# The last two steps' tokens computed with all eight experts behind the recurrence, instead of being sorted

## What was changed

The tokens of the last two steps, 62 and 63, are no longer ranked, scattered, sorted and loaded back. Their 128 rows each are multiplied by the matrices of all eight experts: 16 units of six matmuls, one unit in each of the steps 65 to 80, in two PSUM banks in turn. ScalarE writes an expert's bias into the bank ahead of each unit; VectorE takes from each unit the rows whose expert it is (`copy_predicated`), and then applies weight and residual; ScalarE issues the two plain stores. The expert biases, spread over all partitions, are one more load (1 MB), into two buffers of x that are free by then. Tables and rounds end at step 62, and there are 69 tiles instead of 71. For the last 24 tiles (from tile 45 on) ScalarE writes the bias into the bank as well, and the product has six matmuls instead of seven. The transposes take turns in two banks instead of three, and twelve result buffers are used instead of eight. The diff without the declarations of its semaphores:

```diff
 RW = 2 * D + 16
-NT = NTOK // P + E - 1
+OWN = 2
+TS = T - OWN
+NT = TS + E - 1
...
-ENDS = (4, 8, 12, 16, 20, 24, 28, 32, 36, 40, 44, 48, 52, 56, 60, 62, 64)
-TABLES = (12, 20, 28, 36, 44, 52, 56, 62, 64)
+ENDS = (4, 8, 12, 16, 20, 24, 28, 32, 36, 40, 44, 48, 52, 56, 60, 62)
+TABLES = (12, 20, 28, 36, 44, 52, 56, 62)
...
-PART_A = {12: 14, 62: 63, 64: 65}
-PART_B = {12: 15, 62: 63, 64: 65}
-PART_C = {12: 15, 62: 63, 64: 66}
-PART_D = {12: 16, 62: 63, 64: 66}
-COPY = {12: 17, 62: 64, 64: 67}
-COUNT_ON = {12: 18, 52: 56, 62: 64}
+PART_A = {12: 14, 62: 63}
+PART_B = {12: 15, 62: 63}
+PART_C = {12: 15, 62: 63}
+PART_D = {12: 16, 62: 64}
+COPY = {12: 17, 62: 65}
+COUNT_ON = {12: 18, 52: 56}
...
+NOWN = OWN * E
+OWN_AT = {T + 1 + i: i for i in range(NOWN)}
...
+SEEDED_TILE = FIRST[FINAL - 1]
...
 RB = 14
-RO = 8
+RO = 12
...
-def rnn_moe_kernel(nc, xT, x, cT, Wx, WhR, b2, b_all, weT, be, out):
+def rnn_moe_kernel(nc, xT, x, cT, Wx, WhR, b2, b_all, weT, be2_in, be_all, out):
...
         h0 = sb("h0", [P, KC, P])
-        xg = [sb(f"xg{i}", [P, KC, GW]) for i in range(XR)]
+        xgs = sb("xgs", [P, XR * KC * GW])
+        xg = [xgs[:, i * KC * GW:(i + 1) * KC * GW].rearrange("p (k n) -> p k n", k=KC) for i in range(XR)]
+        be = xgs[:, KC * GW:KC * GW + E * D]
...
         hl = sb("hl", [P, KC, P], F32R)
+        own_hi = [sb(f"own_hi{m}", [P, KC, P], F32R) for m in range(OWN)]
+        own_lo = [sb(f"own_lo{m}", [P, KC, P], F32R) for m in range(OWN)]
+        own_oh = sb("own_oh", [P, OWN, E])
+        own_w = sb("own_w", [P, OWN])
+        own_y = whr[:, :, 0:D]
+        own_out = wx
...
+        def parts_of_h(t):
+            return (hh, hl) if t < TS else (own_hi[t - TS], own_lo[t - TS])
+        own_bank = [acc[T % NA][:, 0:D], hTp[1][:, 0:D]]
...
-        turned, turned_before = banks([tTp], [tTp, hTp[0], hTp[1]], T + 2)
+        turned, turned_before = banks([tTp], [tTp, hTp[0]], T + 2)
...
             load_group(2)
-            sp.dma_start(be2, be).then_inc(be_in, 16)
+            sp.dma_start(be2, be2_in).then_inc(be_in, 16)
...
                     load_rows(t // GS + 3)
+                if t == 57:
+                    sp.wait_ge(xlo_ready, 29)
+                    sp.dma_start(be[:, :], be_all).then_inc(be_all_in, 16)
...
                         while landed < TABLES[j]:
-                            sp.wait_ge(scat[landed // GS % NU], (landed // GS // NU + 1) * (16 * GS))
+                            rows_in = min(GS, TS - landed)
+                            sp.wait_ge(scat[landed // GS % NU], landed // GS // NU * (16 * GS) + 16 * rows_in)
...
                     act.wait_ge(tr_ready, KC * t + k + 1)
-                    nc.scalar.copy(hh[:, k, :], hTp[k][:, 0:P]).then_inc(hi_ready, 1)
+                    nc.scalar.copy(parts_of_h(t)[0][:, k, :], hTp[k][:, 0:P]).then_inc(hi_ready, 1)
...
+            def seed_tile(q, at):
+                if q == SEEDED_TILE:
+                    act.wait_ge(be_all_in, 16)
+                act.wait_ge(t_o, made_before[q] + 1)
+                nc.scalar.copy(made[q][:, 0:D], be[:, bass.ds(at, D)]).then_inc(t_seeded, 1)
+            def seed_own(i):
+                e = i % E
+                if i == 0:
+                    act.wait_ge(be_all_in, 16)
+                    act.wait_ge(lg_ready, T)
+                elif i == 1:
+                    act.wait_ge(own_begun, 1)
+                else:
+                    act.wait_ge(own_taken, i - 1)
+                nc.scalar.copy(own_bank[i % 2], be[:, e * D:(e + 1) * D]).then_inc(own_seeded, 1)
             x_high(1)
+            matrix_at = []
...
                 if t == T:
-                    exps(CHOOSE[T])
+                    act.wait_ge(d_ready, len(ENDS) + 1)
+                    nc.scalar.activation(ex[:, TS:T, :], below[:, TS:T, :], ACT.Exp).then_inc(e_ready, 1)
+                if q is not None and q >= SEEDED_TILE:
+                    if q in FIRST:
+                        j = ROUND_OF[q]
+                        act.wait_ge(tab_ready, j + 1)
+                        matrix_at = entries(act, 1, j, 0, FIRST[j + 1] - FIRST[j], (E - 1) * D)
+                    seed_tile(q, matrix_at[q - FIRST[ROUND_OF[q]]])
+                if t + 1 in OWN_AT:
+                    seed_own(OWN_AT[t + 1])
+            for m in range(OWN):
+                act.wait_ge(own_ready, m + 1)
+                act.dma_start(out[:, TS + m, :], own_out[:, m, :]).then_inc(own_stored, 16)
+            act.wait_ge(own_stored, 16 * OWN)
...
                     dve.wait_ge(hi_ready, KC * t + k + 1)
-                    V.tensor_tensor(hl[:, k, :], hTp[k][:, 0:P], hh[:, k, :].bitcast(F32), ALU.subtract).then_inc(lo_ready, 1)
+                    hi, lo = parts_of_h(t)
+                    V.tensor_tensor(lo[:, k, :], hTp[k][:, 0:P], hi[:, k, :].bitcast(F32), ALU.subtract).then_inc(lo_ready, 1)
...
+            def choose_own():
+                n = slice(TS, T)
+                def over_e(a):
+                    return a[:, n].rearrange("p (s o) -> p s o", o=1).to_broadcast([P, OWN, E])
+                dve.wait_ge(lg_ready, T)
+                step(V.reduce_max(top[:, n], logit[:, n, :], AX.X))
+                V.tensor_tensor(below[:, n, :], logit[:, n, :], over_e(top), ALU.subtract).then_inc(d_ready, 1)
+                dve.wait_ge(d_ready, len(ENDS) + 1)
+                step(V.scalar_tensor_tensor(out=at_top[:, n, :], in0=below[:, n, :], scalar=0.0,
+                                            in1=e_less[:, 0:OWN, :], op0=ALU.is_ge, op1=ALU.mult))
+                step(V.tensor_reduce(choice[:, n], at_top[:, n, :], AX.X, ALU.min))
+                V.tensor_tensor(own_oh[:, :, :], e_less[:, 0:OWN, :], over_e(choice), ALU.is_equal).then_inc(own_oh_ready, 1)
+            def weigh_own():
+                dve.wait_ge(e_ready, len(ENDS) + 1)
+                step(V.reduce_sum(ex_sum[:, TS:T], ex[:, TS:T, :], AX.X))
+                V.reciprocal(own_w[:, :], ex_sum[:, TS:T]).then_inc(own_w_ready, 1)
+            def take_own(i):
+                m, e = divmod(i, E)
+                if i == 0:
+                    dve.wait_ge(own_oh_ready, 1)
+                else:
+                    dve.wait_ge(own_taken, i)
+                dve.wait_ge(own_made, i + 1)
+                if e == 0:
+                    V.tensor_copy(own_y[:, m, :], own_bank[i % 2]).then_inc(own_taken, 1)
+                else:
+                    V.copy_predicated(own_y[:, m, :], own_oh[:, m, e:e + 1].bitcast(U32).to_broadcast([P, D]),
+                                      own_bank[i % 2]).then_inc(own_taken, 1)
+                if e == E - 1:
+                    v, use, s = unit(TS + m)
+                    dve.wait_ge(own_w_ready, 1)
+                    dve.wait_ge(xn_in[v], (use + 1) * 16)
+                    dve.wait_ge(own_taken, i + 1)
+                    V.scalar_tensor_tensor(out=own_out[:, m, :], in0=own_y[:, m, :], scalar=own_w[:, m:m + 1],
+                                           in1=rows[v][:, s, COL_X:COL_X + D], op0=ALU.mult,
+                                           op1=ALU.add).then_inc(own_ready, 1)
...
                     table_d(part_d[t])
-                if t == COPY[T] + 2:
+                if t == T:
+                    choose_own()
+                if t == T + 1:
+                    weigh_own()
+                if t == COPY[TS] + 2:
...
                     finish(q)
+                if t in OWN_AT:
+                    take_own(OWN_AT[t])
...
                     pe.wait_ge(hi_ready, KC * (t - 1) + k + 1)
-                    mm(a, hh[:, k, :], whr_hi[:, k, n])
-                    mm(a, hh[:, k, :], whr_lo[:, k, n])
+                    mm(a, parts_of_h(t - 1)[0][:, k, :], whr_hi[:, k, n])
+                    mm(a, parts_of_h(t - 1)[0][:, k, :], whr_lo[:, k, n])
...
                     pe.wait_ge(lo_ready, KC * (t - 1) + k + 1)
-                    last = mm(acc[t % NA][:, n], hl[:, k, :], whr_hi[:, k, n], stop=(k == KC - 1))
+                    last = mm(acc[t % NA][:, n], parts_of_h(t - 1)[1][:, k, :], whr_hi[:, k, n], stop=(k == KC - 1))
...
                 cols = bass.ds(at, D)
-                if made_before[q] is not None:
-                    pe.wait_ge(t_o, made_before[q] + 1)
-                elif q:
...
-                    pe.wait_ge(lg_ready, T - 1)
-                mm(a, two_ones[:, :], be_parts[:, cols], start=True)
+                if q >= SEEDED_TILE:
+                    pe.wait_ge(t_seeded, q - SEEDED_TILE + 1)
+                else:
+                    if made_before[q] is not None:
+                        pe.wait_ge(t_o, made_before[q] + 1)
+                    elif q:
+                        pe.wait_ge(lg_ready, T - 1)
+                    mm(a, two_ones[:, :], be_parts[:, cols], start=True)
...
+            def apply_own(i):
+                m, e = divmod(i, E)
+                cols = slice(e * D, (e + 1) * D)
+                bank = own_bank[i % 2]
+                pe.wait_ge(own_seeded, i + 1)
```

(25 more changed lines are left out.)

## What the kernel has to compute

```python
xW = einsum('ntd,dh->nth', x, Wx) + b                 # N=128, T=64, D=H=256
h_t = tanh(h_{t-1} @ Wh + xW_t)                       # 64 steps
logits = h @ router_w.T + router_b                    # 8 experts
weights = max(softmax(logits)); top1 = argmax(softmax(logits))
y = h @ expert_w[top1].T + expert_b[top1]
out = x + y * weights
```

## Where the time went without the edit

| | before |
|---|---|
| time, median of 3 runs | 236.14 us (234.85 to 236.67) |
| time of the profiled execution | 234.45 us |
| its span in the profile | 232.7 us |
| mean granted TensorE clock | 0.957 |
| TensorE busy (PE) | 208.5 us, 90% |
| VectorE busy (DVE) | 167.5 us, 72% |
| GpSimd busy (POOL) | 142.7 us, 61% |
| ScalarE busy (ACT) | 123.4 us, 53% |
| share of the chain that ended last | PE 76%, DVE 7%, DMA 6%, issue 3% |

### Profiler output for the unedited kernel

One profiled execution on the slowest core, in us unless ns is written; L12 is line 12 of the kernel. 1 busy time (PEld: TensorE's weight loads), 2 busy tenths in 40 slices (PEclk: granted clock), 3 DMA queues, 4 the chain that ended last, 5 costly groups with the idle time before them and its releaser, 6 DMA issues.

```text
span 232.7 us, 5855 instructions
## 1 busy us (share of the span) xinstructions
PE 208.5 (90%) x1708; PEld 197.0 (85%) x1708; DVE 167.5 (72%) x721; ACT 123.4 (53%) x460; POOL 142.7 (61%) x168
## 2 busy tenths in 40 slices
PE   6999999897999999999999999999995998899400
PEld 3889999797999899999999999999984898899400
DVE  1567788885785798688777887798898767799500
ACT  2678878754666657575757574856541122233100
POOL 8000543615737477777777777676777776777750
PEclk9999999999999999999999999999998579999965
DMA  6999999869979998999999889848987359987210
GB/s 211 406 390 390 395 402 313 275 202 301 361 277 303 346 327 291 281 363 390 327 295 411 270 298 309 323 182 243 379 254 287 149 181 388 388 268 230 95 41 0
DMA packets 31814, 67.13 MB, mean 288 GB/s; under 512 B 4257, under 2 KB 13221, under 8 KB 31654
## 3 DMA queue, kind: packets, MB, share of 16 engines
q1 hardware_dynamic: 22836, 40.65, 53.7%
q0 software_dynamic: 8528, 25.70, 27.8%
q10 hardware_dynamic: 420, 0.40, 0.6%
HBM read 38.89 MB, written 28.77 MB: 291 GB/s over the span
## 4 chain that ended last, share of the span: by engine, by line
PE 76%; DVE 7%; DMA 6%; issue 3%; SPq 2%; POOL 2%; ACT 2%; DVEq 0%; ACTq 0%; POOLq 0%
PE acc L768 43%; PE py L768 18%; PE hTp L820 7%; PE tTp L860 5%; DMA ring<-weT 5%; PE prk L768 2%; POOL out L414 2%; PE hTp L860 2%; DVE hs_lo L705 1%; DVE tile_out L717 1%; DMA out<-tile_out,tile_id 1%; DVE hl L581 1%; ACT hs_hi L513 1%; SPq L312 1%; DVE scan L655 0%
## 5 line engine op out<-in xcount | busy, mean ns | idle before, releaser
L404 POOL DMA_INDIRECT sorted_rows<-rows,slot x64 | 66.8, 1044 | 56.9 <-DVE slot L635 39.4
L414 POOL DMA_INDIRECT out<-tile_out,ring x55 | 54.6, 993 | 19.9 <-issue 14.0
L581 DVE TENSOR_TENSOR hl<-hTp,hh 128x128 fp32r<-128x128 f32 x128 | 31.0, 284 | 15.9 <-ACT hh L483 15.2
L768 PE MATMUL acc<-wx_lo,x_hi 128*128 128x256 f32 x124 | 40.0, 323 | 0.0
L717 DVE SCALAR_TENSOR_TENSOR tile_out<-py,ring 128x256 f32<-128x256 f32 x52 | 25.1, 483 | 19.0 <-PE py L768 18.6
L768 PE MATMUL acc<-whr_hi,hh 128*128 128x264 f32 (+1 forms) x128 | 36.6, 306 | 0.1
L768 PE MATMUL acc<-whr_lo,hh 128*128 128x264 f32 (+1 forms) x128 | 33.8, 285 | 0.0
L483 ACT CAST hh<-hTp 128x128 fp32r<-128x128 f32 x128 | 27.8, 268 | 11.1 <-PE hTp L820 10.9
L465 ACT ACTIVATE rows<-acc 128x256 f32<-128x256 f32 x40 | 15.4, 384 | 34.4 <-PE acc L768 34.4
L768 PE MATMUL acc<-wx_hi,x_hi 128*128 128x256 f32 x124 | 32.1, 281 | 0.0
L768 PE MATMUL acc<-whr_hi,hl 128*128 128x264 f32 (+1 forms) x128 | 26.6, 289 | 2.3 <-issue 1.7
(11 more groups left out here) (129 smaller groups left out, 518.3 us busy)
## 6 DMA issues: line engine op xcount, KB each, us to landing
ring<-sorted_rows SPq DMA_DIRECT2D x71, 264.0 KB, 4.8
rows<-x SPq DMA_DIRECT2D x16, 512.0 KB, 9.7
xg<-xT SPq DMA_DIRECT2D x15, 512.0 KB, 5.7
sorted_rows<-filler SPq DMA_DIRECT2D x8, 264.0 KB, 9.5
ring<-weT SPq DMA_DIRECT2D x1, 2048.0 KB, 11.0
sorted_rows<-rows,slot POOLq DMA_INDIRECT x64, 6.2
out<-tile_out,ring POOLq DMA_INDIRECT x55, 5.7
xg<-xT SPq DMA_DIRECT2D x1, 384.0 KB, 5.0
```

The costliest lines, as they stand in the source:

```text
L404: pool.indirect_dma_start(out=srt[:, :], out_offset=bass.IndirectOffsetOnAxis(ap=slot[:, t:t + 1], axis=0), in_=rows[v][:, s, :], in_offse ...
L414: pool.indirect_dma_start(out=out_rows, out_offset=bass.IndirectOffsetOnAxis(ap=index, axis=0), in_=tile_out[q % RO][:, :], in_offset=None ...
L581: V.tensor_tensor(hl[:, k, :], hTp[k][:, 0:P], hh[:, k, :].bitcast(F32), ALU.subtract).then_inc(lo_ready, 1)
L768: return nc.tensor.matmul(out_, lhsT, rhs, start=start, stop=stop, skip_group_check=True)
```

## Forecast, written ahead of the run

Behind the recurrence TensorE (waiting for VectorE around step 64), then GpSimd's scatters were taken to bound. From 179.2 us, 10 + 21.4 + about 1 gave 211.6; 15.5 more put the last scatter at 227.0, +2.8 us: forecast 238.9 us, range 234.5 to 241.5.

## Timing with the edit

The kernel now needs 0.57% more time.

| | before | changed |
|---|---|---|
| time, median of 20 runs each, side by side | 234.87 us | 236.96 us (234.0 to 239.6) |
| ratio, 95% interval | | 1.0057 (1.0029 to 1.0084) |
| time of the profiled execution | 234.45 us | 239.6 us |
| its span | 232.7 us | 236.0 us |
| last low part of the recurrence (starts) | 173.22 us | 174.46 us |

The account below looks back on a forecast made before the run.

Parts of the forecast that it names:

- That GpSimd is the limit at the end, and four indirect DMAs are worth 5.2 us: At the end GpSimd issues scatters 1.29 us apart without a break; removing four saves 5.2 us if it stays fed.
- That a step costs TensorE 1.64 us while units run, so that GpSimd starves up to step 80: Steps 65 to 80: 0.93 + 0.71 = 1.64 us at full clock, over GpSimd's 1.29; 13 steps take 21.4 us.
- 1.0 for a register load: Term in the sum up to step 80: one register load of about 1 us left exposed on TensorE.
- That the waits of step 64 stay: VectorE's table and choice chain still precedes hs_lo; TensorE starts step 65 at about 179.2 us, against 179.6; clock falls as before.
- Three steps at half clock 10 us: From step 65 on, the clock falls as before and three steps at half clock take 10 us.
- 12 scatters behind tile 56's: 15.5 us: After 211.6 us, 12 scatters take 15.5 us; the last starts at 227.0 against 224.2, so +2.8 us.
- The other way named: Units fill TensorE's waits, clock stays full, register loads hide: about 5 us off, 234 us; no chance of its own given.

## Review

### Why the prediction was right in its mechanism and wrong in its size

The main cause of the measured outcome, 0.57% slower (1.0029 to 1.0084): GpSimd's indirect scatters, one each 1.29 us, are the limit behind the recurrence, and 16 units of six matmuls (0.71 us each), placed one per step right behind it, made TensorE deliver a tile each 1.63 us in that stretch. GpSimd was starved for 8.23 us instead of 1.05, and these 7.18 us are more than the 5.16 us that four indirect DMAs fewer save. Shown twice: with the same units moved twelve steps back, nothing else changed, the kernel took 0.9851 of the time before (0.978 to 0.9923), and with one matmul left of each unit's six also 0.9851 (0.9776 to 0.9926), both some 4.9 us less than the change as made. By the medians of all executions that is 4.0 and 6.6 us less, in the traces 3.4 and 5.75. In both the half-clock spell behind the recurrence, a stretch in which TensorE was granted 0.50 of its clock, was as long as in the changed kernel (6.8 us).

The forecast was 238.9 us from 236.14, 1.2% slower; side by side the change measured 0.57%. In the trace, which the forecast's sum can be laid beside, the last scatter came 1.88 us later behind the recurrence, where 2.8 was forecast. Point by point:

- **That GpSimd is the limit at the end, and four indirect DMAs are worth 5.2 us.** Right: at the end of the changed kernel scatters are 1.29 us apart again, and with the units cut to one matmul the stretch from the recurrence to the last scatter fell by 3.87 us, with 1.4 us more starving than before the change.
- **That a step costs TensorE 1.64 us while units run, so that GpSimd starves up to step 80.** Right: 1.63 us measured, and idle times of 0.6 us or more ahead of most scatters where 0.30 is the fixed distance. The 13 steps at full clock took 21.99 us (188.75 to 210.74), forecast 21.4 and 1.0 for a register load. The 0.78 us of idle time behind that 1.0 was, by its row, a wait for a result of VectorE. What stood exposed in the changed kernel was 0.8 us in steps 72 and 73, where TensorE waited for a bias of ScalarE; with the biases on TensorE it was gone.
- **That the waits of step 64 stay.** Right: step 65 began 6.12 us behind the recurrence's last low part; the forecast put it at 5.98.
- **"Three steps at half clock 10 us".** This is the step that failed, a term that was mis-sized. The spell had been 10.2 us long before and was taken over unchanged. It measured 6.8 us; only steps 65 and 66 ran in it, and steps 65 to 67 took 8.17 us (180.58 to 188.75). That is 1.8 us less than the sum had, where the whole forecast loss was 2.8 us. With the two waits ahead of step 65 filled by matmuls on zeros the clock stayed at 1.00, the same three steps took 5.74 us, and the kernel got 2.4 us faster (2.15 in the trace). So the spell is worth about 2.2 to 2.4 us in the changed kernel; the forecast charged it with 4.8 (10, against three steps of 1.75 us at full clock). The Trainium skill, "TensorE: Matmul & The Clock Gate", section "HAM oscillation — how this bites in real kernels", reckons the cost of a throttled stretch as half its length. By that rule the 6.8 us would cost 3.4, an estimate. The trace agrees for the part in which TensorE had work: 5.52 of the 6.76 us were busy, half of that is 2.8, and the three steps lost 2.4; in the first 1.2 us of the spell TensorE stood waiting anyway.
- **"12 scatters behind tile 56's: 15.5 us".** Too small: they took 16.26 us (211.09 to 227.35), because tile 57's scatter waited another 0.78 us for its tile. The sum also let tile 56's scatter start where TensorE's step 80 ends; it started 0.35 us later (210.74 to 211.09). This offset part of the first error: 1.8 and 0.4 us too much in the steps, 0.1 too little ahead of them and 1.2 too little behind them leave the trace 0.9 us under the forecast's 2.8.
- **The other way named, that the units fill TensorE's waits and the clock stays up.** It didn't happen in the profiled execution: the waits (1.62 and 1.29 us) lie ahead of the first unit, which stands behind tile 41's product, so units can't fill them. Two of the 20 timed executions had a mean granted clock of 0.978 and 0.979 and took 234.08 and 234.0 us; the other 18 lie at 0.964 to 0.972 and 235.26 us or more. That these two had no spell is likely, since the kernel with the filled waits had 0.976 to 0.982, and wasn't traced.

What stays open is why the spell lasted 10.2 us before, 6.8 in the changed kernel, with the units late and with one matmul a unit, and 3.4 with the biases on TensorE, each in one traced execution. It was probably shorter than before in the untraced ones too: 18 of the changed kernel's 20 had a mean granted clock of 0.964 to 0.972, and 19 executions of the kernel before, run beside the experiments, 0.951 to 0.963. No run separates what made it shorter.

### What to carry to other kernels

When one engine is the limit at a steady pace, work taken off it pays only while it is fed: compare, step by step, the feeder's time for a step with the limit's distance (here 1.63 with 1.29 us), not the feeder's total. Extra work of the feeder belongs where the limit has a backlog, not ahead of it; a schedule constant moved by 12 steps turned 0.6% slower into 1.5% faster by the ratios (0.9% slower into 0.8% faster by the medians). And a half-clock spell read from the trace of before shouldn't be copied into a forecast at its old length.

### What the runs showed of the hardware that was not expected

- Two waits of TensorE, 1.62 and 1.29 us with 1.1 us of matmuls between them, came with a fall of the granted clock from 1.00 to 0.50 (at 179.34 us). With the units late the waits were 1.63 and 1.30 us, and the clock fell as well. 14 and 11 matmuls on zeros (bf16, 256 columns) in the waits prevented it: the clock stayed at 1.00 from 174 to 210 us.
- The length of the spell at 0.50 differed between close variants of one kernel: 10.2 us before, 6.8 in three of them, 3.4 in one.
- A bias of 128 x 256 that ScalarE writes to the bank (0.38 us on ScalarE) took a matmul of 0.12 us off TensorE for each tile, but gave 0.78 us over 12 steps instead of 1.4: in two of the steps TensorE waited for ScalarE, which itself waited for VectorE to read the bank.
